# Tile list in two parts: the experts begin on 24 tiles filled by the first sequence pair, and the bias rows are made behind them

### What is the reference?

```python
x = layernorm(x + attn(x))     # x is 4 x 1024 x 128; attn is a gated linear recurrence over T
x = layernorm(x + ffn(x))
# ffn: 8 experts, top 2, 4096 tokens, D = 128, hidden 256
scores = xt @ gate_w
ew, ei = top_k(scores, 2);  ew = softmax(ew)
wE = sum(ew * (ei == expert))                        # per token and expert
h = gelu(einsum('td,edf->etf', xt, w1) + b1)
o = einsum('etf,efd->etd', h, w2) + b2
y = layernorm(xt + o, ln_g, ln_b)                    # per expert
out = einsum('et,etd->td', wE, y)
```

### Which lines change?

The list of tiles is made in two parts. EARLY is 24: the part of the list that full tiles of the first half's rows always cover. The first half's rows are counted after its routing (count_rows in the carry steps of the second half), and VectorE lists 24 full tiles beside the routing of groups 4 and 5. The scatter semaphore is split by half; SyncE loads the first six batches once the first half's 32 stores have landed, pads the buckets before batch 4, and waits for the second half's stores and the second part of the list before batch 6. The split of b2 moves from behind group 5 to in front of group 4. The last group's routing is interleaved with the first batches on TensorE and ScalarE. The three warming products before the experts go. The softmax weights, wE, its transposes and the bias rows x1b move behind the expert batches on all three engines. Eight batches instead of four stand ahead of the loop.

```diff
@@ -110,6 +107,9 @@
 
     BT = 4
 
+    EARLY = (TOP * TOKENS // HALF // P - (E - 1)) // BT * BT
+    EARLY_BATCHES = EARLY // BT
+
     ROUNDS = GROUPS // 2
     OT = 2 * TPG
     NB = 4
...
@@ -334,9 +339,9 @@
 
         def batches(engine, one):
 
-            for b in range(NB):
-                one(b, b, 0)
-            with engine.Fori(1, LOOPED) as i:
+            for b in range(2 * NB):
+                one(b, b % NB, b // NB)
+            with engine.Fori(2, LOOPED) as i:
                 for q in range(NB):
                     one(i * NB + q, q, i)
             for b in range(LOOPED * NB, BATCHES):
...
@@ -345,9 +350,9 @@
         def exists(b):
             return not isinstance(b, int) or b < BATCHES
 
-        def scatters_done(engine):
-
-            engine.wait_ge(scattered, 16 * TOP * TPG * GROUPS)
+        def scatters_done(engine, h):
+
+            engine.wait_ge(scattered[h], 16 * TOP * TPG * QUADS)
 
 
         @block.sync
...
@@ -379,21 +384,26 @@
 
             sp.wait_ge(route_consts_ready, 7)
             sp.dma_start(buckets[PAD_TILE:PAD_TILE + P, :], pad[:]).then_inc(pads_in, 16)
-            sp.wait_ge(pad_rows_ready, 1)
+            first_rows = registers(sp, "first_row")
             ends_of = registers(sp, "bucket_end")
-            for e0 in range(0, E, BT):
-                sp.load(ends_of, pad_row[0:1, e0:e0 + BT])
-                for r in values(sp, ends_of, E * CAP - P):
-                    sp.dma_start(buckets[bass.ds(r, P), :], pad[:]).then_inc(pads_in, 16)
-            first_rows = registers(sp, "first_row")
             sp.wait_ge(table_ready, 1)
-            load_batch_of(sp, first_rows, tile_row, 0)
-            sp.wait_ge(pads_in, 16 * (E + 1))
-            scatters_done(sp)
+            scatters_done(sp, 0)
+
+            def pad_buckets():
+                sp.wait_ge(pad_rows_ready, 1)
+                for e0 in range(0, E, BT):
+                    sp.load(ends_of, pad_row[0:1, e0:e0 + BT])
+                    for r in values(sp, ends_of, E * CAP - P):
+                        sp.dma_start(buckets[bass.ds(r, P), :], pad[:]).then_inc(pads_in, 16)
 
             def load_batch(b, q, turn):
-                if later(b, 1):
-                    load_batch_of(sp, first_rows, tile_row, b)
+                if isinstance(b, int) and b == NB:
+                    pad_buckets()
+                if isinstance(b, int) and b == EARLY_BATCHES:
+                    sp.wait_ge(table_ready, 2)
+                    sp.wait_ge(pads_in, 16 * (E + 1))
+                    scatters_done(sp, 1)
+                load_batch_of(sp, first_rows, tile_row, b)
                 rows_at = values(sp, first_rows, PAD_TILE)
                 if later(b, NB):
                     sp.wait_ge(z_ready, (b - NB + 1) * 2)
...
@@ -551,6 +561,11 @@
                        chosen[:, j:j + 1, :].broadcast_to([P, n, E]), start=False, stop=False)
                 mm(o.rearrange("p (j e) -> p j e", e=E), ones[:], seen[:].unsqueeze(1).broadcast_to([P, TPG, E]),
                    start=False, stop=True).then_inc(ranks_ready, 1)
+
+            def count_rows(groups):
+
+                pe.wait_ge(dest_ready, TOP * groups)
+                mm(ps_rank[:, COUNT0:COUNT0 + E], ones[:], seen[:], start=True, stop=True).then_inc(counts_ready, 1)
 
             pe.wait_ge(ident_ready, 1)
             transpose_x(0)
...
@@ -667,6 +682,8 @@
             mixer_out_local(4)
             for n in range(CARRY_STEPS):
                 carry_step(1, n)
+                if n == 1:
+                    count_rows(QUADS)
                 idle_products(2)
 
             mixer_out_carry(4)
...
@@ -675,34 +692,18 @@
             mixer_out(5)
             idle_products(6)
             ranks(4)
-            for g in range(5, GROUPS):
+            for g in range(5, GROUPS - 1):
                 tokens(g)
-                if g + 1 < GROUPS:
-                    mixer_out(g + 1)
+                mixer_out(g + 1)
                 ranks(g)
-
-            pe.wait_ge(dest_ready, TOP * GROUPS)
-            mm(ps_rank[:, COUNT0:COUNT0 + E], ones[:], seen[:], start=True, stop=True).then_inc(counts_ready, 1)
-
-            pe.wait_ge(wE_ready, 1)
-            pe.wait_ge(activated, 2 * GROUPS)
-            for h in range(HALF):
-                ins = tr(ps_w[0][:, block_of(h)], wE[:, 0, h * QUADS * TPG:(h + 1) * QUADS * TPG, :]
-                         .rearrange("p t e -> p (t e)"), ident)
-            ins.then_inc(wE_transposed, 1)
-            pe.wait_ge(moe_weights_in, 16 * MOE_LOADS)
-            pe.wait_ge(wET_ready, 1)
-            for g in range(GROUPS):
-                h, q = g // QUADS, g % QUADS
-                if g >= 2:
-                    pe.wait_ge(x1b_ready, g - 1)
-                mm(ps_w[g % 2][:], wET[:, h, :], lnb_sb[:, tiles_of(q), :].rearrange("k j d -> k (j d)"),
-                   start=True, stop=True).then_inc(bias_product, 1)
+            tokens(GROUPS - 1)
 
             def transpose_batch(b, q, turn):
                 pe.wait_ge(xb_in[q], 16 * BT * (turn + 1))
                 if later(b, 2):
                     pe.wait_ge(xbT_ready, b - 1)
+                elif b == 1:
+                    pe.wait_ge(counts_read, 2)
                 for s in range(BT):
                     ins = tr(ps_tx[q % 2][:, s * P:(s + 1) * P], xb[q][:, s, 0:P], ident)
                 ins.then_inc(xb_transposed, 1)
...
@@ -712,6 +713,8 @@
                 if h == 0:
                     pe.wait_ge(xbT_ready, b + 1)
                     pe.wait_ge(w1_copied, (b + 1) * (BT // 2))
+                    if isinstance(b, int) and b == 0:
+                        pe.wait_ge(tokens_copied, 2 * GROUPS)
                 if later(b, 2):
                     pe.wait_ge(hidden_ready, (b - 2) * BT + 2 * h + 2)
                 for s in range(2 * h, 2 * h + 2):
...
@@ -735,6 +738,8 @@
                     ins.then_inc(down_product, 1)
 
             def expert_batch(b, q, turn):
+                if isinstance(b, int) and b == EARLY_BATCHES:
+                    pe.wait_ge(table_ready, 2)
                 load_batch_of(pe, experts, tile_expert, b)
                 e = values(pe, experts, E - 1)
                 for h in range(BT // 2):
...
@@ -747,17 +752,28 @@
 
             experts = registers(pe, "pe_expert")
             pe.wait_ge(table_ready, 1)
-            pe.wait_ge(x1b_ready, GROUPS)
-
-            scatters_done(pe)
-            pe.wait_ge(b2_steps, 2 * PARTS - 1)
-            for _ in range(IDLE_PRODUCTS):
-                mm(ps_hid[0][:], ident, R[:, 0:TPG, :].rearrange("p l d -> p (l d)"), start=True, stop=True)
+            pe.wait_ge(moe_weights_in, 16 * MOE_LOADS)
             transpose_batch(0, 0, 0)
-            transpose_batch(1, 1, 0)
+            ranks(GROUPS - 1)
             for h in range(BT // 2):
                 up(0, 0, h)
+            count_rows(GROUPS)
+            pe.wait_ge(b2_steps, 2 * PARTS - 1)
+            transpose_batch(1, 1, 0)
             batches(pe, expert_batch)
+
+            pe.wait_ge(wE_ready, 1)
+            for h in range(HALF):
+                ins = tr(ps_w[0][:, block_of(h)], wE[:, 0, h * QUADS * TPG:(h + 1) * QUADS * TPG, :]
+                         .rearrange("p t e -> p (t e)"), ident)
+            ins.then_inc(wE_transposed, 1)
+            pe.wait_ge(wET_ready, 1)
+            for g in range(GROUPS):
+                h, q = g // QUADS, g % QUADS
+                if g >= 2:
+                    pe.wait_ge(x1b_ready, g - 1)
+                mm(ps_w[g % 2][:], wET[:, h, :], lnb_sb[:, tiles_of(q), :].rearrange("k j d -> k (j d)"),
+                   start=True, stop=True).then_inc(bias_product, 1)
 
 
         @block.scalar
...
@@ -868,15 +884,10 @@
                 .then_inc(ends_ready[1], 1)
             copy_state(L - 1)
 
-            for g in range(4, GROUPS):
+            for g in range(4, GROUPS - 1):
                 copy_tokens(g)
                 normalise_x1(g)
                 second_payload(g)
-
-            act.wait_ge(gaps_ready, 1)
-            f(th[:], gap[:], ACT.Tanh, scale=0.5).then_inc(tanh_ready, 1)
-            act.wait_ge(wE_transposed, 1)
-            f(wET[:].rearrange("k h c -> k (h c)"), ps_w[0][:, 0:HALF * P], ACT.Copy).then_inc(wET_ready, 1)
 
             def copy_xbT(b, q):
                 act.wait_ge(xb_transposed, b + 1)
...
@@ -909,6 +920,8 @@
 
             def expert_batch(b, q, turn):
                 e = values(act, experts[(q + 1) % 2], E - 1)
+                if isinstance(b, int) and b + 2 == EARLY_BATCHES:
+                    act.wait_ge(table_ready, 2)
                 if exists(b + 2):
                     load_experts(b + 2, q + 2)
                 for h in range(BT // 2):
...
@@ -922,16 +935,28 @@
 
             experts = [registers(act, f"act_expert{i}_") for i in range(2)]
             act.wait_ge(table_ready, 1)
+            act.wait_ge(moe_weights_in, 16 * MOE_LOADS)
             for b in range(2):
                 load_experts(b, b)
```

(175 more changed lines are left out.)

### What did one profiled run look like?

The page is one execution under the profiler, slowest core; times in us unless marked ns, Lnnn a source line. Parts: engine busy times, 40 slices in busy tenths (PEclk is TensorE's granted clock), DMA queues, the critical chain, the costliest instruction groups (busy, mean ns, idle before and its releaser), DMA issues.

```text
span 294.0 us, 5551 instructions
## 1 busy us (share of the span) xinstructions
PE 201.8 (69%) x1223; PEld 152.4 (52%) x1226; DVE 182.0 (62%) x902; ACT 139.1 (47%) x404; POOL 149.6 (51%) x185
## 2 busy tenths in 40 slices
PE   4989998897896533088799999999999970000000
PEld 2567765666554422033588888888888850000000
DVE  1354528879028997925056666766666681399994
ACT  2423335656203303340396777767768610052765
POOL 7000000777775777773037767767767775042330
PEclk9999999996699775559999999999999995555555
DMA  5970000111111111421423343343333110950113
GB/s 174 299 226 12 0 1 2 46 56 56 47 52 44 47 45 56 118 63 47 104 66 94 93 105 92 90 106 89 92 98 86 48 57 12 372 204 1 71 71 143
DMA packets 22372, 25.61 MB, mean 87 GB/s; under 512 B 4388, under 2 KB 16569, under 8 KB 22348
## 3 DMA queue, kind: packets, MB, share of 16 engines
q1 hardware_dynamic: 17958, 16.84, 19.2%
q0 software_dynamic: 4352, 8.50, 8.8%
q10 hardware_dynamic: 38, 0.01, 0.0%
HBM read 14.15 MB, written 11.71 MB: 88 GB/s over the span
## 4 chain that ended last, share of the span: by engine, by line
PE 47%; DVE 24%; POOL 8%; issue 8%; DMA 5%; ACT 5%; SPq 1%; ACTq 0%; POOLq 0%; DVEq 0%
PE bank L720 11%; PE bank L730 10%; POOL y_rows L1437 5%; POOL buckets L1429 4%; DVE by_token L1322 3%; PE bank L447 3%; PE bank L732 3%; PE bank L466 3%; PE bank L448 3%; DVE st L1334 2%; PE bank L707 2%; ACT pay L799 2%; PE bank L539 2%; PE bank L516 2%; DMA by_token<-y_rows 2%
## 5 line engine op out<-in xcount | busy, mean ns | idle before, releaser
L1429 POOL DMA_INDIRECT buckets<-pay,dest x64 | 63.2, 987 | 65.9 <-ACT pay L799 49.1
L1437 POOL DMA_INDIRECT y_rows<-powers_then_yb,row_ids x72 | 70.9, 985 | 41.4 <-DVE powers_then_yb L1287 23.4
L730 PE MATMUL bank<-w_sb,hidden 128*128 x288 | 47.8, 288 | 0.0
L903 ACT ACTIVATE hidden<-bank,bcol 128x128 f32<-128x128 f32 x144 | 41.0, 374 | 7.7 <-PE bank L720 7.6
L720 PE MATMUL bank<-xbT,x_tok 128*128 128x128 f32 x288 | 41.1, 287 | 0.0
L730 PEld LDWEIGHTS bank<-w_sb,hidden 128*128 128x128 f32 x288 | 37.7, 191 | 2.5
L720 PEld LDWEIGHTS bank<-xbT,x_tok 128*128 128x128 f32 x288 | 34.7, 191 | 2.2
L893 ACT ACTIVATE x_tok<-w_sb 128x256 f32 x72 | 26.3, 431 | 0.8 <-issue 0.8
L1287 DVE SCALAR_TENSOR_TENSOR powers_then_yb<-z1T,powers_then_yb,gbc 128x128 f32<-128x128 f32 x72 | 22.3, 350 | 5.7 <-DVE powers_then_yb L1283 0.7
L885 ACT ACTIVATE xbT<-bank 128x512 f32<-128x512 f32 x18 | 10.8, 597 | 29.8 <-PE bank L707 28.7
L942 ACT ACTIVATE by_token<-by_token,scale 128x128 f32<-128x128 f32 (+1 forms) x32 | 9.8, 388 | 29.9 <-DVE scale L1312 29.9
(11 more groups left out here) (169 smaller groups left out, 383.5 us busy)
## 6 DMA issues: line engine op xcount, KB each, us to landing
gates_then_xb<-buckets SPq DMA_DIRECT2D x72, 64.5 KB
by_token<-y_rows SPq DMA_DIRECT2D x8, 520.0 KB, 7.0
x_tok<-in_L_attn_x_dram SPq DMA_DIRECT2D x8, 256.0 KB, 4.8
out_dram<-x1b SPq DMA_DIRECT2D x8, 256.0 KB, 2.5
y_rows<-powers_then_yb,row_ids POOLq DMA_INDIRECT x72, 2.3
w_sb<-in_L_ffn_w_dram SPq DMA_DIRECT2D x1, 1024.0 KB
buckets<-pay,dest POOLq DMA_INDIRECT x64, 2.3
buckets<-pad SPq DMA_DIRECT2D x9, 64.5 KB, 2.6
```

What stands on the lines that cost most here:

```text
L730: mm(ps_o[h][:, i * P:(i + 1) * P], hidden[q % 2][:, s, c, :], w2_sb[:, bass.ds(e * (FC * P) + c * P, P)], start=(c == 0), stop=False)
L903: ins = f(hidden[q % 2][:, s, c, :], ps_hid[(q % 2) * 2 + s // 2][:, at:at + P], ACT.Gelu, bias=bcol[:, bass.ds(e[s] * FC + BIAS_ROW + c, 1)])
L1429: pool.indirect_dma_start(buckets, bass.IndirectOffsetOnAxis(ap=dest[:, k, t:t + 1], axis=0), pay[k][:, t, :], None).then_inc(scattered, 16)
L1437: pool.indirect_dma_start(y_rows, bass.IndirectOffsetOnAxis(ap=row_ids[q][:, s:s + 1], axis=0), yb[q][:, s, :], None, bounds_check=TOKENS ...
```

### How fast was the old version?

| | before |
|---|---|
| time, median of 3 | 295.02 us |
| the profiled execution: time, span | 295.8 us, 294.0 us |
| busy PE / DVE / ACT / POOL, share of the span | 69% / 62% / 47% / 51% |
| routing stores (L1429), 64 | 63.2 us busy, 987 ns each |
| result stores (L1437), 72 | 70.9 us busy, 985 ns each |
| granted TensorE clock, span mean | 0.842 |

### What did the forecast say?

GpSimd, never waiting for a result, was taken to become the limit: 295.0 us, less 17 us at its last result store, plus 3 us for the bias rows at the end, gives 281 us, 8 times in 10 within 276 to 288.

### Did it help?

New time over old: 0.9646, so faster.

The changed kernel takes 284.68 us (median of 4 runs, 284.52 to 285.65 us), the kernel before 295.18 us beside it (4 runs, 294.75 to 296.22 us): ratio 0.9646, 95% interval 0.9618 to 0.9673. The profiled execution has a span of 283.0 us, against 294.0 us.

A forecast was written before the change was run, and what follows sets the result against it.

The forecast's parts named there:

- The entry: Start of the experts: TensorE's first down product estimated at 128 us, 18.5 us earlier than 146.74 us.
- the split of b2: On VectorE ahead of group 4: about 4.7 us of work, delaying group 4 and the routing stores behind it by 3 us.
- GpSimd was named the limit: Result stores: 72 at 1.28 us without waiting from 138.7 us, the last beginning at 229.6 us, 17 us less.
- The bias rows at the end: VectorE after the experts: 14 us to 239.3 us, perhaps 3 us more, against loaded rows at 237.1 us; 3 us given back.
- The route to a slower end: First six expert batches at TensorE's half clock, up to 4 us more each: about 301 us; slower given 0.05.

### Why was the prediction right in direction and 3.7 us too low?

**The main cause.** The experts are a gapless stretch of TensorE, some 97 us long before and after, so the time follows TensorE's entry into them. The first down product of the experts comes 13.84 us earlier (132.90 against 146.74 us) because the first six batches read buckets that the first sequence pair has filled. With these batches made to wait for all routing stores, and the last group's routing finished ahead of them, the kernel took 303.31 us against 284.68 us. The second half of the cause is room: with the bias rows put back ahead of the experts the first down product came at 147.46 us and the kernel took 296.36 us. Neither part alone beats the 295 us of before. Together they win 13.8 us at the entry and give 2.3 us back at the end (the last expert row to the first output row).

**The entry was mis-sized: 128 us forecast, 132.90 us measured.** This step failed. The 128 us was an estimate without a sum; it named ScalarE's last payloads, weight copies and gelus, and the split of b2, moved ahead of group 4, was charged with 3 us. The 3 us was right for group 4 itself (3.07 us). But with the split moved to a place where VectorE idles, the first down product came 5.73 us earlier, counted from group 4's token products, and the kernel took 280.25 us. Measured against a second kernel whose program is the same up to there (the one with the bias rows left out) it is 4.55 us, so the echo of the split, what it costs beyond its 3 us, is 1.6 to 2.7 us. What the rows show behind the echo is TensorE's clock: the split holds up group 4's routing on VectorE, TensorE waits 4.22 us for that, and then takes 2.18 us for group 5's eight token products and 1.91 us for each of the two groups of products behind them, at a granted clock of 0.50 from 97 to 103 us; with the split moved it had waited 1.27 us and took 1.20, 1.02 and 1.05 us, at a granted clock of 1.00 from 90 to 98 us. There the clock fell one group later, and group 6's token products took 2.16 us. The Trainium skill, "TensorE: Matmul & The Clock Gate", Part 1: The HAM clock gate, lists two states of TensorE's clock, idle at 1.2 GHz and busy at 2.4 GHz; this trace agrees, with granted clocks of 0.50 and 1.00 and eight products in 2.18 against 1.20 us. The second part that the forecast left out is ScalarE's order: four weight copies for the first batch stand ahead of the last group's token copy. In the kernel whose first batches wait for all routing stores they stand behind it, and the last group's statistics came 1.0 to 1.6 us sooner. Echo and order are 2.6 to 4.3 of the 4.9 us missed, if they add up, which no run tested. The rest is open; the up to 1.0 us by which the profiled executions differ ahead of group 4 (86.16 us for its products before, 87.18 us after) can be a part of it.

**GpSimd was named the limit, and is not.** This step failed too, and it is the term of the sum that was off: 17 us less at GpSimd's last store were forecast, 13.2 us measured (246.70 to 233.53 us). The forecast let the 72 result stores start at 138.7 us and run without a wait at 1.28 us each, the last at 229.6 us. The start (139.25 us) and the pace (1.28 to 1.29 us where stores follow each other) were nearly right, but from 178 us on stores again wait for VectorE's rows, up to 0.52 us, and the last starts at 233.53 us, 3.4 us after 139.25 + 71 x 1.28 = 230.1 us. Four stores take 5.2 us; TensorE's batch takes 5.42 us. GpSimd comes free some 2 us after the first two result rows are made (137.1 us), and gains about a quarter of a microsecond per batch until it has caught up. Here the queue that started behind was the faster one, and set nothing in the end. Even in the kernel with the split moved, with the first down product at 126.32 us, the stores went back to waiting for VectorE from 174 us on. That a sum on the wrong limit came within 3.7 us is in part luck: the two paces, and so the two ends, lie close together.

**The bias rows at the end were nearly right.** The forecast had them end after the loaded rows arrive, giving back 2 to 5 us, with 3 us taken. They took 12.9 us (230.37 to 243.24 us) and put off the first output row by 2.2 us; with them left out it came 7.44 us after the last store, as in the kernel before, in place of 9.63 us.

**The route to a slower end did not open.** It was TensorE staying at half clock through six batches. The granted clock is 0.54 from 120 to 128 us, 0.92 from 133 to 140 us and 1.00 from 140 us on, so at most the entry and a part of the first batch ran at half clock. What the removed warming products would have saved there was not tried; where the first batches wait for all routing stores, the first down product came 14.34 us after the last of these, against 12.36 us in the kernel before, which has the warming products.

Put together: the forecast took 17 us off for GpSimd's last store and 3 us back; measured on the same store it is 13.2 us off (246.70 to 233.53 us) and 2.2 us back, so 11.0 us of span and 10.5 us of time. Most of the 3.7 us that the forecast of 281 us lacks is the late entry: with the split moved, the first down product came at 126.32 us, the last store began at 229.65 us, where the forecast had it, and the kernel took 280.25 us.

### What carries over to other kernels?

When work is moved forward to overlap a tail, cost its entry on every engine that has to finish something first, in the order in which that engine's program is written: here four weight copies and a 4.7 us split, placed ahead of a dependent chain, took back 4.6 to 5.7 us (the split) and 1.0 to 1.6 us (the copies) of the early start, each measured with the other in place. A step that is needed much later belongs where its engine idles: the same split, moved into a 6.35 us gap, made the kernel 4.4 us faster. And of two queues the one that starts behind stays the limit only if it is also the slower one per item, or if the items run out first: here 5.2 us for four stores against 5.42 us for a batch caught up in some 40 us.

### What was not expected of the hardware?

TensorE's entry into dense work at half clock is not of one length. The first expert batch took 5.42 us in the changed kernel, 7.29 us with the split moved and 7.16 us without the bias rows; the next batch took 5.42 us in all three. The granted clock was back at 1.00 from 135 us in the first and from 133 us in the second, which had entered 6.58 us earlier. The kernel without the bias rows has the same program up to that batch as the changed kernel, so the difference between these two is not of the edit. With the split moved the first down product came 6.58 us earlier (126.32 against 132.90 us), the second batch 4.16 us earlier (136.29 against 140.45 us) and the end 4.4 us: the slow first batch kept a part of the gain.
